# Half of the attention projections take their bias from a broadcast row and VectorE instead of from a matmul and ScalarE

## The chip, the cores and the metric

The kernel runs on all 8 cores of one Trainium2 chip. Every core computes two of the sixteen batch elements and they exchange nothing. The metric is the device time of the slowest core in microseconds (us).

## What is computed

One decoder layer: causal self-attention with rotary embedding, cross-attention against a context of 1500 rows, and a mixture of 16 experts of which 4 are taken. The change touches only the first of the three, of which this is the core:

```python
q = jnp.einsum('bpd,hde->bphe', resid_pre, W_Q) + b_Q
k = jnp.einsum('bpd,hde->bphe', resid_pre, W_K) + b_K
v = jnp.einsum('bpd,hde->bphe', resid_pre, W_V) + b_V
q = _apply_rotary(q, cos, sin)
k = _apply_rotary(k, cos, sin)
scores = jnp.einsum('bqhd,bkhd->bhqk', q, k) / ATTN_SCALE
scores = jnp.where(causal[None, None], scores, jnp.zeros((), dtype=scores.dtype))
max_v = jnp.max(jnp.abs(scores), axis=-1, keepdims=True)
attn_w = sgn * jnp.exp(sgn * scores - max_v)
attn = attn_w / (jnp.sum(jnp.abs(attn_w), axis=-1, keepdims=True) + 1e-06)
z = jnp.einsum('bkhd,bhqk->bqhd', v, attn)
out = jnp.einsum('bqhd,hdm->bqm', z, W_O) + b_O
```

The model dimension is 256, there are 16 heads of 128, and a core holds 2 x 56 = 112 rows of x. All of it is in 32-bit floats.

## The kernel before

The kernel is written engine by engine. For each phase (self-attention, cross-attention, context, experts) there is a function per engine, and semaphores tie them together. Each engine runs its own instructions strictly in the order in which they were written.

In self-attention the projections are cut into 12 chunks, c0 to c11, of 512 columns (4 heads) each. The kinds go q, k, v, q, k, v and so on, so that three chunks make a head group j of four (j = c // 3). The seventh projection is c6, a q; c7 is its k, c8 its v; c9, c10 and c11 are q, k and v of the last group. TensorE makes a chunk with two matmuls over the halves of the model dimension (L630, each in two passes, which is why the profile shows x4) and a third one (L634) that adds the bias: a "hot" column selects the chunk's row out of all the bias rows, held as high and low parts in one 128-row tile, and multiplies it into the same PSUM bank. The chunk then lies in one of two PSUM banks (`k.pj[n % 2]`), and a projection may only start when the chunk two before has been read out of its bank. ScalarE reads it out: to `biased` for q and k ("copy", L466), to `v` for v ("values", L470).

A q or k chunk is rotated next. GpSimd makes the crossed products (L527, L528), VectorE the product with the cosine (step "rotate", L572) and the sum (step "rotated", L580), and TensorE turns the result with four transposes (L640). Per head group there follow score (TensorE L646), mask and greatest magnitude (VectorE L587 to L592), sign and exponential (ScalarE L478 to L483), sum and reciprocal (VectorE L596 to L599), weighting (GpSimd L531), a turn (L652), the mix with v (L659), and the output projection (L665), which VectorE adds to x (L603).

Between these steps stands work for the cross-attention that needs nothing of x: the context is projected to keys in units of six matmuls (L215), which ScalarE squares (L173), VectorE sums (L199) and GpSimd raises to the power -1/2 (L191). GpSimd also splits the context's low part (L180), which releases a staging buffer and with it the next context load.

The order is set by a table of numbers. Each step of chunk c gets the time c plus a lag (`A_CHUNK_LAGS`, `A_VALUES`), each step of a head group the time of its k chunk plus a lag, and all steps are sorted by time (`attention_order`); every engine goes through this one list and takes its own part of each step. The loads stand in a second list (`attention_loads`) and are all issued from SyncE's queue. A load that waits there for a semaphore holds back all loads behind it.

Of the kernel before, what the change touches and what calls it, by code (L numbers as in the profile page):

```python
# [12 lines left out]
ALU = mybir.AluOpType  # L13
# [11 lines left out]
KC = C // 128  # L25
# [52 lines left out]

NW = 4
FILL = (6, 1, 6, 10, 3)  # L80
KEY_STAGES = 3
# [228 lines left out]

A_VALUES = 1.27
A_CHUNK_LAGS = {"copy": 0.68, "rotate": 1.44, "rotated": 2.05, "turn": 2.01, "turn_read": 2.06}
# [13 lines left out]
A_KEY_LOADS = (-16, -13)  # L326
A_WEIGHT_LEAD = 3.83
A_OUT_LOADS = (1.3, 7.1, 8.43, 14.53)
A_PART_LOADS = (-14, 0.18, 1.2, 3.2, 3.6, 5.25, 8.32, 10.5, 14.48)
# [17 lines left out]
def attention_order():  # L347

    steps = [(-3, "turn_x", 0), (A_SCALES, "scales", 0)] + [(time, name, n) for name, times in A_CONTEXT.items() for n, time in enumerate(times)]
    times = spread(*A_UNIT_PARTS)  # L350
    for n in range(len(times) // UNITS_N):
        steps += [(A_FIRST_PARTS[name][n] if n < len(A_FIRST_PARTS[name]) else times[UNITS_N * n] + lag, name, n)
                  for name, lag in A_PART_LAGS.items()]
    for i in range(HC):
        steps += [(time + i, name, i) for name, time in A_TURN_KEYS.items()]
    for c, (kind, j) in enumerate(ATTN_CHUNKS):
        steps += [(c, "project", c)]
        steps += [(c + A_VALUES, "values", c)] if kind == "v" else [(c + lag, name, c) for name, lag in A_CHUNK_LAGS.items()]
        steps += [(c + lag, name, j) for name, lag in A_HEAD_LAGS.items()] if kind == "k" else []
    steps += unit_steps(0, times, A_UNIT_LAGS, A_POWER_LAG)  # L360
    return in_order(steps)


def attention_loads():

    steps = [(time, name, 0) for name, time in A_FIRST_LOADS.items()]
    steps += [(c - A_WEIGHT_LEAD, "weights", c) for c in range(NW, NA + NW)]
    for name, times in (("weights", A_FIRST_WEIGHTS), ("keys", A_KEY_LOADS), ("context", A_PART_LOADS), ("out", A_OUT_LOADS)):
        steps += [(time, name, n) for n, time in enumerate(times)]
    return in_order(steps)  # L370


def attention_phase(nc, k):
    order = attention_order()
    keys = KeyUnits(k)
    with ExitStack() as ctx:
# [3 lines left out]
        def sig(name):  # L380
            return k.sig(f"a_{name}")
# [4 lines left out]

        b_raw, b_r = sb("b_raw", [HOT, CH]), k.q_lo[0:HOT].rearrange("p k b s -> p (k b s)")[:, 0:CH]
        wo = [k.spare[0][:, j * HC * C:(j + 1) * HC * C].rearrange("p (h c) -> p h c", h=HC) for j in range(2)]
# [6 lines left out]
        bo = sb("bo", [T2, C])  # L395

        loaded, x_loaded, b_loaded = k.loaded, sig("x_loaded"), k.b_loaded
# [4 lines left out]
        ident_done, b_zeroed, b_ready = sig("ident_done"), sig("b_zeroed"), k.b_ready  # L402
        wk_centred = sig("wk_centred")
# [22 lines left out]
        def sync(sp):  # L426
            for step, n in attention_loads():
                if step == "x":
                    sp.dma_start(k.x[:], k.d_x).then_inc(x_loaded, 16)
                if step == "biases":  # L430
                    sp.wait_ge(b_zeroed, 1)
                    for row in (0, LO_ROW):
                        sp.dma_start(b_raw[row:row + NA, :], k.d_attn_b).then_inc(b_loaded, 16)
                if step == "rotations":
                    sp.dma_start(k.tables[:, 0:T_CAUSAL], k.d_tables[:, 0:T_CAUSAL]).then_inc(tables_loaded, 16)
# [16 lines left out]
        def scalar(act):  # L452
            for step, n in order:
# [6 lines left out]
                if step == "ctx_hi":  # L460
                    keys.split_hi(act, n)
                if step == "copy":
                    i = rope_n(n)
                    act.wait_ge(k.projected, n + 1)
                    wait(act, tok_done, i - 1)
                    act.activation(biased[i % 2], k.pj[n % 2], ACT.Copy).then_inc(biased_done, 1)  # L466
                if step == "values":
                    act.wait_ge(k.projected, n + 1)
                    wait(act, mixed, n // 3 - 1)
                    act.activation(k.v[n // 3 % 2][:].rearrange("p h e -> p (h e)"), k.pj[n % 2], ACT.Copy).then_inc(v_done, 1)  # L470
# [31 lines left out]
        def gpsimd(pool):  # L502
            link = Chain(pool_step).on(pool)
            pool.memset(b_raw[:], 0.0).then_inc(b_zeroed, 1)
            link(pool.memset(k.mhalf[:], -0.5))
            link(pool.memset(k.ident[:], 0.0))
            pool.affine_select(out=k.ident[:], in_=k.ident[:], compare_op=ALU.not_equal, fill=1.0, base=0,
                               pattern=[[-1, 128]], channel_multiplier=1).then_inc(ident_done, 1)

            pool.wait_ge(ident_done, 1)  # L510
            pool.tensor_tensor(k.hot[:], k.ident[0:HOT, 0:E], k.ident[0:HOT, LO_ROW:LO_ROW + E], ALU.add).then_inc(k.hot_done, 1)
            pool.wait_ge(k.ln_var, 1)
# [23 lines left out]
        def vector(dve):  # L536
# [9 lines left out]
            for step, n in order:  # L546
# [61 lines left out]
        def tensor(pe):  # L608
            for step, n in order:
                if step == "turn_x":  # L610
                    pe.wait_ge(ident_done, 1)
                    keep_busy(pe, k, FILL[0])
# [5 lines left out]
                if step == "project":  # L618
# [10 lines left out]
                    for kc in range(KC):  # L629
                        pe.matmul(k.pj[n % 2], xT[:, kc, :], k.w[n % NW][:, kc, :], start=kc == 0, stop=False)  # L630
                    if n == 0:
                        pe.wait_ge(k.hot_done, 1)
                        pe.wait_ge(b_ready, 1)
# [1107 lines left out]
def decoder_layer(nc, d, out):  # L1741
# [8 lines left out]
    with ExitStack() as whole:  # L1750
# [27 lines left out]
        k.normed, k.x_turned, k.x_copied = sig("normed"), sig("x_turned"), sig("x_copied")  # L1778
        k.b_loaded, k.b_ready, k.hot_done, k.loaded = (sig(name) for name in ("b_loaded", "b_ready", "hot_done", "loaded"))
        k.projected, k.q_lo_done = sig("projected"), sig("q_lo_done")  # L1780
# [38 lines left out]
        def experts_in(flat):  # L1819
            size = KC * 2 * I  # L1820
            return [flat[:, n * size:(n + 1) * size].rearrange("p (k n) -> p k n", k=KC) for n in range(flat.shape[1] // size)]

        in_q = over("w1_in_q", "q_hi", [128, IN_Q * KC * 2 * I])
        k.w1 = experts_in(in_q[:]) + [buffer[:].rearrange("p j g e -> p (j g e)").rearrange("p (k n) -> p k n", k=KC) for buffer in sq]
# [142 lines left out]
```

## Time and profile before

| | us |
|---|---|
| median of 3 runs | 378.98 (378.57 to 379.69) |
| the profiled execution | 377.81 |
| its span, slowest core | 376.0 |
| spans of the 8 cores | 375.1 to 376.0 |

| engine | busy us | share of the span |
|---|---|---|
| TensorE (PE) | 360.1 | 96% |
| VectorE (DVE) | 232.1 | 62% |
| ScalarE (ACT) | 204.2 | 54% |
| GpSimd (POOL) | 119.8 | 32% |

The granted TensorE clock is 1.000 on every core. The self-attention's projections c0 to c11 stand between about 7 and 62 us of the span, and its last addition to x starts at 91.41 us. All profile rows come from core 7, the slowest. Between the span and the time of the same execution lie 377.81 - 376.0 = 1.8 us.

### The profile page before, as it was taken

The numbers are of one execution on the slowest core, as the hardware profiler recorded it, in microseconds if no ns is written. First come the engines' busy times: TensorE is split into PE (matmuls) and PEld (weight loads), VectorE is DVE, ScalarE is ACT, GpSimd is POOL, SyncE is SP. The second block draws the span as 40 slices with busy tenths as digits, with TensorE's granted clock in tenths as the row PEclk, the third lists the DMA queues.
The fourth block names the chain that finished last, engine by engine and source line by source line (L and its number), as shares of the span: only waits on it lengthen the run. The fifth ranks groups of instructions, "written<-read, shape, count | busy, mean of one in ns | idle before, by whom it ended". The sixth has DMA issues, their size and how long they took to land.

```text
span 376.0 us, 6015 instructions; the slowest of 8 cores (375.1 to 376.0 us)
## 1 busy us (share of the span) xinstructions
PE 360.1 (96%) x2098; PEld 299.2 (80%) x2098; DVE 232.1 (62%) x592; ACT 204.2 (54%) x416; POOL 119.8 (32%) x112
## 2 busy tenths in 40 slices
PE   6699999998999999989999999999999999999997
PEld 4256676886765677678879999997999999999995
DVE  2588847653594668784755455445542748688976
ACT  1356565642857766674867567447644685231110
POOL 2414747657355454684003012003030036300000
PEclk9999999999999999999999999999999999999999
DMA  6997351920664331026796524331627155999920
GB/s 185 269 251 215 80 173 28 269 66 0 127 167 127 113 112 56 1 84 134 157 230 160 135 83 123 83 83 35 164 61 239 29 168 151 239 312 330 331 75 13
DMA packets 21021, 53.18 MB, mean 141 GB/s; under 512 B 2816, under 2 KB 8064, under 8 KB 20864
## 3 DMA queue, kind: packets, MB, share of 16 engines
q1 hardware_dynamic: 20992, 52.80, 50.6%
q8 instruction: 17, 0.28, 0.3%
q14 instruction: 12, 0.10, 0.1%
HBM read 52.58 MB, written 0.21 MB: 140 GB/s over the span
## 4 chain that ended last, share of the span: by engine, by line
PE 81%; DVE 5%; ACT 4%; DMA 4%; POOL 3%; issue 1%; SPq 1%; ACTq 0%
PE banks L1460 16%; PE banks L215 14%; PE banks L1433 14%; PE banks L1707 8%; PE banks L1444 5%; PE banks L1716 4%; PE banks L974 4%; DMA spare<-ctx_wk_dram 4%; PE banks L630 3%; PE banks L665 2%; POOL krs L191 2%; PE banks L1471 1%; PE banks L1486 1%; PE banks L659 1%; PE banks L1487 1%
## 5 line engine op out<-in xcount | busy, mean ns | idle before, releaser
L1372 DVE TENSOR_TENSOR PT_lo<-banks,PT_hi 125x512 fp32r<-125x512 f32 x42 | 27.8, 685 | 36.9 <-ACT PT_hi L1276 36.8
L1460 PE MATMUL banks<-PT_hi,c_c_hi 125*128 125x256 f32 (+1 forms) x144 | 44.4, 308 | 0.2 <-issue 0.2
L1276 ACT ACTIVATE PT_hi<-banks 125x512 fp32r<-125x512 f32 x42 | 23.9, 595 | 37.3 <-PE banks L1444 37.3
L1460 PE MATMUL banks<-PT_lo,c_c_hi 125*128 125x256 f32 (+1 forms) x144 | 43.3, 301 | 0.0
L1460 PE MATMUL banks<-PT_hi,c_c_lo 125*128 125x256 f32 (+1 forms) x144 | 43.3, 300 | 0.0
L199 DVE TENSOR_REDUCE kss<-sq 125x4 f32<-125x512 f32 x48 | 32.3, 679 | 13.6 <-ACT sq L173 13.5
L1333 POOL TENSOR_TENSOR c_c_lo<-sq,c_c_hi 125x768 fp32r<-125x768 f32 x8 | 14.8, 1848 | 72.5 <-ACT c_c_hi L1309 72.5
L173 ACT ACTIVATE sq<-banks 125x512 f32<-125x512 f32 x48 | 28.7, 601 | 15.8 <-PE banks L215 15.7
L191 POOL TENSOR_TENSOR krs<-kss,mhalf 125x16 f32<-125x16 f32 x12 | 36.3, 3024 | 1.0
L1433 PE MATMUL banks<-cT_hi,q_hi 128*128 128x500 f32 x84 | 34.3, 408 | 0.0
L1433 PE MATMUL banks<-cT_hi,q_lo 128*128 128x500 f32 x84 | 32.8, 391 | 0.0
L1433 PE MATMUL banks<-cT_lo,q_hi 128*128 128x500 f32 x84 | 32.6, 389 | 0.0
L1270 ACT ACTIVATE c_P<-c_P,c_rsum 128x500 f32<-128x500 f32 x42 | 28.5, 704 | 2.5 <-DVE c_rsum L1367 2.5
L1357 DVE CUSTOM_DVE_ANT_0 c_P<-banks,inv_dev 128x1500 f32<-128x1500 f32 x12 | 20.6, 1720 | 13.3 <-PE banks L1433 13.3
L1460 PEld LDWEIGHTS banks<-PT_hi,c_c_hi 125*128 125x128 f32 x144 | 27.3, 189 | 0.7 <-issue 0.3
L1460 PEld LDWEIGHTS banks<-PT_lo,c_c_hi 125*128 125x128 f32 x144 | 27.3, 190 | 0.5
L1460 PEld LDWEIGHTS banks<-PT_hi,c_c_lo 125*128 125x128 f32 x144 | 27.3, 189 | 0.0
L630 PE MATMUL banks<-w,a_xT 128*112 128x512 f32 x48 | 22.8, 597 | 4.4 <-DMA w<-w_dram 4.4
L1263 ACT ACTIVATE c_P<-c_P,c_ebias 128x1500 f32<-128x1500 f32 x14 | 21.7, 1549 | 9.4 <-DVE c_ebias L1363 9.4
L1444 PE MATMUL banks<-ident,c_P 128*125 128x128 f32 x168 | 23.9, 277 | 1.5 <-ACT c_P L1270 1.4
L1444 PEld LDWEIGHTS banks<-ident,c_P 128*125 128x125 f32 x168 | 22.0, 187 | 3.8 <-ACT c_P L1270 2.5
L1609 ACT ACTIVATE d_sg<-d_a 128x224 f32<-128x224 f32 x16 | 6.2, 390 | 32.0 <-DVE d_a L1637 32.0
(278 smaller groups left out, 867.7 us busy)
## 6 DMA issues: line engine op xcount, KB each, us to landing
w<-w_dram SPq DMA_DIRECT2D x24, 512.0 KB, 6.2
stageT<-ctxT_dram SPq DMA_DIRECT2D x15, 250.0 KB, 5.9
w_in_q<-w_dram SPq DMA_DIRECT2D x7, 512.0 KB, 6.8
d_w<-w_dram SPq DMA_DIRECT2D x14, 256.0 KB, 13.8
d_w<-w_dram SPq DMA_DIRECT2D x6, 512.0 KB, 15.4
sq<-ctx_dram SPq DMA_DIRECT2D x8, 375.0 KB
stageT<-proj_w_dram SPq DMA_DIRECT2D x9, 256.0 KB, 4.1
spare<-attn_wo_dram SPq DMA_DIRECT2D x4, 512.0 KB, 6.9
```

The costliest lines, as they stand in the source:

```text
L173: act.activation(k.sq[u % 4], k.p_keys[u % 2][0:TT_C], ACT.Square, scale=float(D) ** -0.5).then_inc(k.k_squared, 1)
L191: pool.tensor_tensor(out, sums, half, ALU.pow).then_inc(k.k_powed, 1)
L199: dve.tensor_reduce(out, k.sq[u % 4], AX_X, ALU.add).then_inc(k.k_summed, 1)
L215: ins = pe.matmul(k.p_keys[u % 2][0:TT_C].rearrange("p g e -> p (g e)"), x[:, kc, t0:t0 + TT_C], w[:, kc, half * CH:(half + 1) * CH], star ...
L630: pe.matmul(k.pj[n % 2], xT[:, kc, :], k.w[n % NW][:, kc, :], start=kc == 0, stop=False)
L1270: act.mul(at, at, rsum[:, i % 4:i % 4 + 1]).then_inc(scaled, 1)
L1276: act.activation(k.PT_hi[0:TT_C, SLOT_OF[i], 4 * r:4 * r + 4, :], turned_at(i, r), ACT.Copy).then_inc(PT_hi_done, 1)
L1372: dve.tensor_tensor(k.PT_lo[0:TT_C, at[0], at[1], :], turned_at(i, r), k.PT_hi[0:TT_C, at[0], at[1], :].bitcast(F32), ALU.subtract).then_i ...
L1433: ins = pe.matmul(scores(i)[:, t, :], x[:, kc, b, m * QR:(m + 1) * QR], c[:, kc, :], start=n == 0, stop=n == len(terms) - 1)
L1444: ins = pe.transpose(turned_at(i, r)[:, a, :], P[i % 2][:, j * TT_C:(j + 1) * TT_C], k.ident[:])
L1460: ins = pe.matmul(mixed_at(n, kc), c[:, j, kc * 128:(kc + 1) * 128], p[0:TT_C, slots(n), j, :], start=j == 0 and t == 0, stop=j == NT_C - ...
L1707: ins = pe.matmul(ph[e % NPH][:, j, :], k.w1[e][:, kc, j * 128:(j + 1) * 128], xT[:, kc, :], start=kc == 0, stop=kc == KC - 1)
```

## The change

From c6 on (`FIRST_ADDED = 6`) the bias is no longer added by a matmul. Two new loads bring the bias rows of c6 to c8 and of c9 to c11 into SBUF, each broadcast to the 112 rows of x (112 x 1536 floats, 672 KB). The PSUM bank is read by VectorE, which adds the row on the way; ScalarE no longer touches these chunks. The steps "copy" and "values" of the six chunks therefore move from ScalarE's instructions to VectorE's; "copy" keeps its place in the list, "values" goes from c + 1.27 to c + 1.46. The new tile lies over `q_hi`, which self-attention doesn't use. The tile with the high and low bias rows moves to the end of `q_lo`. Three semaphores of GpSimd's first results (bias tile zeroed, identity made, hot columns made) become one that counts to 1, 2 and 3.

```diff
-A_VALUES = 1.27
+A_VALUES, A_VALUES_ADDED = 1.27, 1.46
+A_BIAS_LOADS = (3.65, 6.5)
...
-        steps += [(c + A_VALUES, "values", c)] if kind == "v" else [(c + lag, name, c) for name, lag in A_CHUNK_LAGS.items()]
+        steps += [(c + (A_VALUES if c < FIRST_ADDED else A_VALUES_ADDED), "values", c)] if kind == "v" else [(c + lag, name, c) for name, lag in A_CHUNK_LAGS.items()]
...
+                if step == "bias_rows":
+                    c = FIRST_ADDED + ADDED_RUN * n
+                    sp.dma_start(k.bias_rows[:, ADDED_RUN * n:ADDED_RUN * (n + 1), :].rearrange("p c n -> p (c n)"),
+                                 k.d_attn_b[c:c + ADDED_RUN, :].rearrange("(o c) n -> o (c n)", o=1).to_broadcast([T2, ADDED_RUN * CH])).then_inc(rows_loaded[n], 16)
...
-                if step == "copy":
+                if step == "copy" and n < FIRST_ADDED:
...
-                if step == "values":
+                if step == "values" and n < FIRST_ADDED:
...
-            pool.memset(b_raw[:], 0.0).then_inc(b_zeroed, 1)
+            pool.memset(b_raw[:], 0.0).then_inc(pool_made, 1)
...
+                if step in ("copy", "values") and n >= FIRST_ADDED:
+                    dve.wait_ge(rows_loaded[(n - FIRST_ADDED) // ADDED_RUN], 16)
+                    dve.wait_ge(k.projected, n + 1)
+                    bias = k.bias_rows[:, n - FIRST_ADDED, :]
+                    if step == "copy":
+                        i = rope_n(n)
+                        wait(dve, tok_done, i - 1)
+                        dve.tensor_tensor(biased[i % 2], k.pj[n % 2], bias, ALU.add).then_inc(biased_done, 1)
+                    else:
+                        wait(dve, mixed, n // 3 - 1)
+                        dve.tensor_tensor(k.v[n // 3 % 2][:].rearrange("p h e -> p (h e)"), k.pj[n % 2], bias, ALU.add).then_inc(v_done, 1)
...
                     for kc in range(KC):
-                        pe.matmul(k.pj[n % 2], xT[:, kc, :], k.w[n % NW][:, kc, :], start=kc == 0, stop=False)
+                        ins = pe.matmul(k.pj[n % 2], xT[:, kc, :], k.w[n % NW][:, kc, :], start=kc == 0, stop=n >= FIRST_ADDED and kc == KC - 1)
+                    if n >= FIRST_ADDED:
+                        ins.then_inc(k.projected, 1)
+                        continue
```

On VectorE, between the sum of head group 0 (RECIPROCAL) and the rotation of c7, the rows before the change are these. The first `tok` product (L572) belongs to c6, the second to c7; L587 to L592 mask head group 1; `kss` is the sum of a key unit's squares.

```order
L599 RECIPROCAL sm<-sm 112x4 [waits dve_step]
L199 TENSOR_REDUCE kss<-sq 125x4 [waits k_squared] x2
L572 TENSOR_TENSOR tok<-spare_51,tables 112x512 [waits a_turned,a_biased_done]
L199 TENSOR_REDUCE kss<-sq 125x4 [waits k_squared]
L587 TENSOR_TENSOR sc<-banks,tables 112x448 [waits a_scored]
L591 TENSOR_REDUCE mx<-sc 112x4 [waits a_masked]
L592 TENSOR_SCALAR mx<-mx 112x4 [waits dve_step]
L580 TENSOR_TENSOR tok<-tok,spare_52 112x512 [waits a_crossed_done,a_cosined]
```

With the change the same place reads as follows (line numbers are those of the changed kernel).

```order
L618 RECIPROCAL sm<-sm 112x4 [waits dve_step]
L200 TENSOR_REDUCE kss<-sq 125x4 [waits k_squared]
L581 TENSOR_TENSOR spare_51<-banks,bias_rows 112x512 [waits a_tok_done,projected,a_bias_rows_loaded0]
L200 TENSOR_REDUCE kss<-sq 125x4 [waits k_squared]
L591 TENSOR_TENSOR tok<-spare_51,tables 112x512 [waits a_turned,a_biased_done]
L581 TENSOR_TENSOR spare_51<-banks,bias_rows 112x512 [waits a_tok_done,projected,a_bias_rows_loaded0]
L200 TENSOR_REDUCE kss<-sq 125x4 [waits k_squared]
L606 TENSOR_TENSOR sc<-banks,tables 112x448 [waits a_scored]
L610 TENSOR_REDUCE mx<-sc 112x4 [waits a_masked]
L611 TENSOR_SCALAR mx<-mx 112x4 [waits dve_step]
L599 TENSOR_TENSOR tok<-tok,spare_52 112x512 [waits a_crossed_done,a_cosined]
```

Two additions (L581, c6 and c7) now stand in this stretch, and the one of c7 stands ahead of the mask of group 1 and of the last step of c6's rotation.

In SyncE's queue, from the context's loads after c6's and c7's weights on, the rows before the change are these.

```order
L159 DMA stageT<-ctxT_dram 128x2x250 x2
L270 DMA w<-w_dram 128x1024 x2
L159 DMA stageT<-ctxT_dram 128x2x250
L270 DMA w<-w_dram 128x1024
L450 DMA spare_51<-attn_wo_dram 128x1024
```

With the change there are two more loads among them.

```order
L160 DMA stageT<-ctxT_dram 128x2x250 x2
L440 DMA bias_rows<-attn_b_dram 112x1536
L271 DMA w<-w_dram 128x1024 x2
L160 DMA stageT<-ctxT_dram 128x2x250
L271 DMA w<-w_dram 128x1024
L440 DMA bias_rows<-attn_b_dram 112x1536
L458 DMA spare_51<-attn_wo_dram 128x1024
```

The first bias load stands ahead of the weights of c8 and c9, the second behind those of c10 and ahead of the output weights of head group 1.

## Rows read from the trace of the kernel before

**Rows 1.** Page, part 1: busy time, share of the span, instructions.

```profile
PE 360.1 (96%) x2098; PEld 299.2 (80%) x2098; DVE 232.1 (62%) x592; ACT 204.2 (54%) x416; POOL 119.8 (32%) x112
```

**Rows 2.** Windows, core 7: us, busy PE, PEld, DVE, ACT, POOL, clock, DMA share, GB/s.

```profile
26.60:87.00 60.40, 60.37 (x295) 45.10 (x295) 40.39 (x76) 36.29 (x77) 36.86 (x32) 1.00 0.48 136
36.00:43.00 7.00, 7.00 (x40) 5.22 (x38) 6.60 (x12) 4.23 (x9) 3.90 (x4) 1.00 0.01 4
44.00:52.00 8.00, 8.00 (x39) 5.46 (x38) 3.93 (x9) 4.40 (x11) 5.14 (x4) 1.00 0.97 282
52.00:58.00 6.00, 6.00 (x32) 4.24 (x31) 3.82 (x6) 3.60 (x8) 3.61 (x4) 1.00 0.04 14
```

**Rows 3.** Chain of waits, 26 to 64 us: start, us, what.

```profile
36.01 0.23 PE banks L634
...
42.77 0.24 PE banks L634
43.01 1.39 PE banks L215 x6
...
46.55 0.23 PE banks L634
46.79 0.38 PE banks L640 x4
...
57.49 0.24 PE banks L634
...
62.21 0.23 PE banks L634
62.44 0.39 PE banks L640 x4
```

**Rows 4.** Chain of waits, 84 to 124 us.

```profile
87.08 0.44 DVE x L603
...
119.63 1.72 PE banks L974 x4
121.35 0.21 PE banks L1018
```

**Rows 5.** The bias tile's rows, 29 to 64 us: duration ns min/median/max.

```profile
L634 PE MATMUL banks<-q_lo,hot x7: 793/797/803, 31.3 to 61.6; 128*112 128x512 f32 x7
```

**Rows 6.** VectorE by line and shape, 26 to 96 us: count, busy us, mean ns.

```profile
L572 DVE TENSOR_TENSOR tok<-spare,tables 112x512 f32<-112x512 f32 x6 | 7.4, 1237 | 0.0
...
L587 DVE TENSOR_TENSOR sc<-banks,tables 112x448 f32<-112x448 f32 x4 | 2.5, 613 | 1.7 <-PE banks L646 1.7
L603 DVE TENSOR_TENSOR x<-banks,x 112x256 f32<-112x256 f32 x4 | 1.7, 424 | 8.9 <-PE banks L665 8.9
```

**Rows 7.** Timeline of VectorE: start, us.

```profile
37.84 1.25 DVE L199 TENSOR_REDUCE kss<-sq 125x4 f32<-125x512 f32 x2
39.01 1.89 DVE L572 TENSOR_TENSOR tok<-spare,tables 112x512 f32<-112x512 f32 x1
...
41.41 0.61 DVE L587 TENSOR_TENSOR sc<-banks,tables 112x448 f32<-112x448 f32 x1
...
42.79 0.69 DVE L580 TENSOR_TENSOR tok<-tok,spare 112x512 f32<-112x512 f32 x1
...
61.56 0.68 DVE L580 TENSOR_TENSOR tok<-tok,spare 112x512 f32<-112x512 f32 x1
```

**Rows 8.** Timeline of GpSimd: start, us.

```profile
60.65 3.19 POOL L191 TENSOR_TENSOR krs<-kss,mhalf 125x16 f32<-125x16 f32 x1
```

**Rows 9.** Timeline of SyncE's queue: start, us.

```profile
29.27 3.16 SPq L270 DMA_DIRECT2D w<-w_dram  x2
...
42.86 0.43 SPq L450 DMA_DIRECT2D spare<-attn_wo_dram  x1
```

**Rows 10.** Landing of c8's weights, the first load of Rows 9.

```profile
DMA to landing us min/median/max: 6.5/6.5/6.5
```

**Rows 11.** Landing of the output weights issued at 42.86.

```profile
DMA to landing us min/median/max: 7.8/7.8/7.8
```

**Rows 12.** Broadcast rows of 6000 bytes, loads of 94 to 656 KB, 20 of them.

```profile
DMA to landing us min/median/max: 4.5/6.2/13.0
```

More of the change, by code:

```diff
@@ L79 @@
 NW = 4
+FIRST_ADDED, ADDED_RUN = 6, 3
 FILL = (6, 1, 6, 10, 3)
@@ L367, in attention_loads @@
     steps += [(c - A_WEIGHT_LEAD, "weights", c) for c in range(NW, NA + NW)]
-    for name, times in (("weights", A_FIRST_WEIGHTS), ("keys", A_KEY_LOADS), ("context", A_PART_LOADS), ("out", A_OUT_LOADS)):
+    for name, times in (("weights", A_FIRST_WEIGHTS), ("keys", A_KEY_LOADS), ("context", A_PART_LOADS), ("out", A_OUT_LOADS), ("bias_rows", A_BIAS_LOADS)):
         steps += [(time, name, n) for n, time in enumerate(times)]
@@ L385, in attention_phase @@
         xn, xT = sb("xn", [T2, C]), sb("xT", [128, KC, T2])
-        b_raw, b_r = sb("b_raw", [HOT, CH]), k.q_lo[0:HOT].rearrange("p k b s -> p (k b s)")[:, 0:CH]
+        b_raw, b_r = sb("b_raw", [HOT, CH]), k.q_lo[0:HOT].rearrange("p k b s -> p (k b s)")[:, KC * B * NH * S - CH:]
         wo = [k.spare[0][:, j * HC * C:(j + 1) * HC * C].rearrange("p (h c) -> p h c", h=HC) for j in range(2)]
@@ L395, in attention_phase @@
         bo = sb("bo", [T2, C])
+        rows_loaded = [sig(f"bias_rows_loaded{n}") for n in range((NA - FIRST_ADDED) // ADDED_RUN)]
         loaded, x_loaded, b_loaded = k.loaded, sig("x_loaded"), k.b_loaded
@@ L401, in attention_phase @@
         pool_step = sig("pool_step")
-        ident_done, b_zeroed, b_ready = sig("ident_done"), sig("b_zeroed"), k.b_ready
+        pool_made, b_ready = sig("pool_made"), k.b_ready
+        B_ZEROED, IDENT, HOT_ROWS = 1, 2, 3
         wk_centred = sig("wk_centred")
@@ L430, in sync @@
                 if step == "biases":
-                    sp.wait_ge(b_zeroed, 1)
+                    sp.wait_ge(pool_made, B_ZEROED)
                     for row in (0, LO_ROW):
                         sp.dma_start(b_raw[row:row + NA, :], k.d_attn_b).then_inc(b_loaded, 16)
+                if step == "bias_rows":
+                    c = FIRST_ADDED + ADDED_RUN * n
+                    sp.dma_start(k.bias_rows[:, ADDED_RUN * n:ADDED_RUN * (n + 1), :].rearrange("p c n -> p (c n)"),
+                                 k.d_attn_b[c:c + ADDED_RUN, :].rearrange("(o c) n -> o (c n)", o=1).to_broadcast([T2, ADDED_RUN * CH])).then_inc(rows_loaded[n], 16)
                 if step == "rotations":
@@ L507, in gpsimd @@
             pool.affine_select(out=k.ident[:], in_=k.ident[:], compare_op=ALU.not_equal, fill=1.0, base=0,
-                               pattern=[[-1, 128]], channel_multiplier=1).then_inc(ident_done, 1)
-            pool.wait_ge(ident_done, 1)
-            pool.tensor_tensor(k.hot[:], k.ident[0:HOT, 0:E], k.ident[0:HOT, LO_ROW:LO_ROW + E], ALU.add).then_inc(k.hot_done, 1)
+                               pattern=[[-1, 128]], channel_multiplier=1).then_inc(pool_made, 1)
+            pool.wait_ge(pool_made, IDENT)
+            pool.tensor_tensor(k.hot[:], k.ident[0:HOT, 0:E], k.ident[0:HOT, LO_ROW:LO_ROW + E], ALU.add).then_inc(pool_made, 1)
             pool.wait_ge(k.ln_var, 1)
@@ L610, in tensor @@
                 if step == "turn_x":
-                    pe.wait_ge(ident_done, 1)
+                    pe.wait_ge(pool_made, IDENT)
                     keep_busy(pe, k, FILL[0])
@@ L629, in tensor @@
                     for kc in range(KC):
-                        pe.matmul(k.pj[n % 2], xT[:, kc, :], k.w[n % NW][:, kc, :], start=kc == 0, stop=False)
+                        ins = pe.matmul(k.pj[n % 2], xT[:, kc, :], k.w[n % NW][:, kc, :], start=kc == 0, stop=n >= FIRST_ADDED and kc == KC - 1)
+                    if n >= FIRST_ADDED:
+                        ins.then_inc(k.projected, 1)
+                        continue
                     if n == 0:
-                        pe.wait_ge(k.hot_done, 1)
+                        pe.wait_ge(pool_made, HOT_ROWS)
                         pe.wait_ge(b_ready, 1)
@@ L1778, in decoder_layer @@
         k.normed, k.x_turned, k.x_copied = sig("normed"), sig("x_turned"), sig("x_copied")
-        k.b_loaded, k.b_ready, k.hot_done, k.loaded = (sig(name) for name in ("b_loaded", "b_ready", "hot_done", "loaded"))
+        k.b_loaded, k.b_ready, k.loaded = (sig(name) for name in ("b_loaded", "b_ready", "loaded"))
         k.projected, k.q_lo_done = sig("projected"), sig("q_lo_done")
@@ L1821, in experts_in @@
             return [flat[:, n * size:(n + 1) * size].rearrange("p (k n) -> p k n", k=KC) for n in range(flat.shape[1] // size)]
+        k.bias_rows = over("bias_rows", "q_hi", [T2, NA - FIRST_ADDED, CH])
         in_q = over("w1_in_q", "q_hi", [128, IN_Q * KC * 2 * I])
```

## The prediction

> **What bounds the kernel now.** I read the page's busy times first: TensorE is busy 96% of the span, no other engine over 62% [rows 1]. A mean over stages doesn't settle one stage, so the windows come next. From 26.6 to 87.0 us, which holds c5 to c11 and most of the attention behind them, TensorE is busy 60.37 of 60.40 us at full clock, VectorE 40.39, ScalarE 36.29 and GpSimd 36.86 [rows 2]. The reader is to see that TensorE waits for nobody there: a matmul taken out of its row shortens the path by its own step, and work given to VectorE costs nothing until it makes TensorE late. The chain of waits says the same in detail: from 26.6 to 87.05 us it runs over TensorE alone, the bias matmuls L634 among its links [rows 3]. From 87 to 91 us it goes back and forth between TensorE and others (VectorE's addition at 87.08 [rows 4], a copy of ScalarE), and each link hangs on TensorE's link before it, so that an earlier TensorE makes them all earlier.
>
> **Matmuls removed.** Six L634, one in each of c6 to c11. The profile has two prices for one. As a row it lasts 0.80 us (797 ns) [rows 5], but that is from its start to its modelled end, and neighbours overlap. As a link of the chain, what the path pays, it is 0.23 or 0.24 us: the six are c6's at 36.01, then 42.77, 46.55, c9's of 0.23 at 52.58, 57.49 and c11's at 62.21 [rows 3]. The projection of the next phase has no bias matmul, and its four passes take 1.72 us with the next instruction right behind, at 121.35 [rows 4]; nothing else is paid for leaving a bias out. I take 0.23 to 0.24: 6 x 0.233 = 1.40 us. The ends are 0 (all eaten) and 6 x 0.80 = 4.8 us.
>
> The Trainium skill ("VectorE: DVE Perf Modes", the section on the TRN2 errata) gives a matmul of 512 columns 518 cycles of 2.4 GHz, 0.216 us; by it the sum would be 1.30 us. The chain's link is 0.233 us, and the sum stays with that.
>
> **Additions on VectorE.** Six of 112x512, one operand in PSUM. The nearest rows: mask from PSUM, 448 columns, 613 ns; addition to x from PSUM, 256 columns, 424 ns [rows 6]. Between them a column costs 189/192 = 0.98 ns, so 512 columns cost 0.68 us, in all 4.1 us. The window has 60.4 - 40.4 = 20 us of VectorE idle [rows 2]. What counts is where in VectorE's fixed row they stand. ScalarE loses six copies, which only helps: TensorE does not wait for it here.
>
> **First tight place, c6 and c7.** Sums start at 37.84 and the pair takes 1.25 [rows 7]; c6's addition goes behind the first, at about 38.5, ends at 39.2. c6's product then starts about 0.6 later than 39.01 and even at its present 1.89 us ends by 41.5 [rows 7]. Next stands c7's addition, and it must wait for TensorE's c7. That projection ends now at 43.01; without the bias matmuls of c6 and c7 at 43.01 - 0.47 = 42.54 [rows 3]. Behind the waiting addition are queued a sum, the mask of group 1 (now 41.41) and the last step of c6's rotation (now 42.79). They follow: addition 42.55 to 43.2, sum to 43.8, mask from 43.8. From mask to last step it is 42.79 - 41.41 = 1.38, so the last step starts at 45.2 and ends at 45.9. TensorE wants it for the turn of c6, which starts now at 46.79 [rows 3] and, three bias matmuls earlier, at 46.79 - 0.70 = 46.09. A margin of 0.2 us is left of 3.3 us today. I cost it at 0.1 us. Masked scores of group 1 reach ScalarE some 2 us later; its exponential stands behind the turn of c6 in ScalarE's row, so that is hidden.
>
> **Second place, c9 and c10.** The additions of c8 and c9 follow the reciprocal of group 1 near 52 us; c9 is then ready about 53.3, where ScalarE's copy came later. c10's addition stands ahead of the mask of group 2 and waits for its projection, now over at 57.49 + 0.24 = 57.73, then at 57.73 - 5 x 0.233 = 56.56 [rows 3]; mask and c9's last step stay where they are in time, near 60 us, against a turn of c9 that moves from 62.44 to 62.44 - 1.40 = 61.04 [rows 3]. Margin 0.6 us. Nothing.
>
> **The two loads.** 672 KB each. The first takes the place of c8's weights in the queue, at 29.27 [rows 9]. Those, 512 KB, landed after 6.5 us, at 35.8 [rows 10]. The 160 KB more cost at 282 GB/s [rows 2] 0.6 us: 36.4. VectorE asks at 38.5. The second takes the place of the output weights at 42.86 [rows 9]; they landed after 7.8 us, at 50.7 [rows 11]; so with 0.6 and a slightly later start about 51.5, asked for at 52 or later. The bytes, 1.38 MB, are 4.9 us of moving at 282 GB/s; the transfers stand nearly still from 36 to 43 (share 0.01) and from 52 to 58 (0.04) [rows 2], so the weights behind are 2.5 us later and land before use: c8's near 38.3, wanted where its projection starts, at 46.55 - 1.72 - 0.47 = 44.4. SyncE pays two issues of about 0.4 us, in a queue that mostly waits. Cost 0; bounds below, among the rivals. A gain from them is excluded, since no load leaves the queue.
>
> **The merged semaphore and the moved bias tile.** The same instructions wait for the same results: the counts 1, 2 and 3 come from one engine in its order. Cost 0, and no gain, since no wait disappears.
>
> **Sum.** -1.40 + 0.1 = -1.3 us. The profiled execution would go from 377.81 to 376.5 (span 376.0 to 374.7). It lies 1.2 us under the median of 378.98, so the median to expect is 378.98 - 1.3 = 377.7. Behind 91 us no instruction changes, and all waits there hang on earlier results of the same core, so the shift should reach the end whole.
>
> **Rivals.**
>
> *The gain stays in VectorE's row (no difference).* Rotation steps of VectorE vary: L572 lasts 1237 ns in the mean and 1.89 us at 39.01, L580 0.68 in a quiet moment [rows 6, 7]. GpSimd's crossed products, which run beside them, now start at other times. One such stretch of 1.2 us (1.89 - 0.68) on c6's last step uses up the 0.2 of margin and 1.0 us of the gain: 378.98 - 0.4 = 378.6. For it: margins of 0.2 and 0.6 us are small. Against it: c7's addition waits for TensorE anyway, which absorbs what came before it.
>
> *More than the sum.* If the row of 0.80 us held more path than the chain gives, say 0.35 each, the gain is 2.1: 376.9. The projection without bias at 119.63 speaks against it [rows 4].
>
> *A bias load comes late (slower).* Place: VectorE at c6's addition. With the addition, a sum and a product of 1.89 behind it (3.2 us), the point from which it decides is a landing at 42.54 - 3.2 = 39.4 us. Beyond that, and after 0.2 of margin, each us late is one us of TensorE. Other loads of broadcast rows take 4.5, 6.2 and at most 13.0 us [rows 12]; 13.0 from 29.27 is 42.3, a loss of 2.7 against a gain of 1.4: 380.3. For it: the queue is full up to 36 us, and the load reads the same 6144 bytes 112 times. Against it: the median of 6.2.
>
> *GpSimd's power blocks VectorE (slower).* With c7's copy ready at 43.2, its crossed products end near 44.8 and a power of 3.19 us (that of L191 at 60.65 [rows 8]) starts near 45.1, just ahead of c6's last step at 45.2. If it held that step to its end, the step would end at 48.3 + 0.7 = 49.0 instead of 45.9, TensorE would lose 2.9 and the time be 378.98 - 1.4 + 2.9 = 380.5. Against it: the same step ran in 0.68 at 61.56 beside the power of 60.65 to 63.84 [rows 7, 8].
> The Trainium skill ("SBUF — State Buffer", section "SBUF: two separate sides") states this as a rule: a VectorE instruction with two SBUF inputs and a GpSimd instruction exclude each other for the whole instruction. By that rule the time would be this rival's; the row at 61.56 contradicts it for the power. It would leave the new additions alone, having one SBUF input each.
>
> **Chances.** The forecast, 1.1 to 1.6 us of gain: 0.52. Gain kept by VectorE, net within 0.3%: 0.28. More than the sum: 0.08. Late load 0.08, power 0.04. What a measurement can tell is about 0.3%, 1.1 us. The forecast case lies just over that; I count 0.45 of its 0.52 as faster. Faster 0.45 + 0.08 = 0.53; same 0.07 + 0.28 = 0.35; slower 0.12. The range goes from 376.8 (just under the larger gain) to 379.3, leaving out most of the slower cases: under 0.2. The forecast's own range is 377.4 to 377.9.
>
> **What would show it.** Right: the chain from 26 to 87 us again over TensorE alone; 1.72 us of L630 followed directly by the next instruction; the last addition to x starting near 90.1 instead of 91.4. VectorE's c7 addition waiting for the projection, and c6's turn near 46.1. Wrong: TensorE idle ahead of the turn of c6 (released by VectorE: second rival; if VectorE itself waited for a bias load, the third), additions above 0.7 us, or a shift at 91 us that is gone at the end.

## The result, and the profile after

The changed kernel takes 377.58 us in the median of 14 runs, against 378.90 for the kernel before in 14 runs on the same chips. The ratio is 0.9966, with a 95% interval of 0.9954 to 0.9978, which leaves out 1: the gain of 1.3 us is small, but clear of the noise. In some executions the cores of one die show a lower granted clock and end later (one of these 14, at 408.84 us); medians of times count every execution, while ratios and the spans and stretches compared below leave such cores or executions out. The profiled execution went from 377.81 to 376.99 us and its span from 376.0 to 375.2.

From here on rows of the changed kernel come from core 4, its slowest; those of before were from core 7. The page's first part, which answers [rows 1]:

```profile
PE 361.1 (96%) x2092; PEld 299.2 (80%) x2092; DVE 234.8 (63%) x598; ACT 200.9 (54%) x410; POOL 118.6 (32%) x112
```

Six matmuls fewer, six instructions of VectorE more, six of ScalarE fewer. The sums of busy time say nothing on the gain: TensorE's is even 1 us larger, and it comes from another core. What shows it is a measure from one fixed instruction to another. I take the start of the row of twelve context matmuls (L215, now L216) that stands between the projections of c4 and c5, at about 26 us, and the start of the last addition to x, at about 91 us. Below this is called the stretch. It isn't counted from the zero of the span because its first end lies between 24 and 28 us from core to core and from run to run. The kernel before, the chain of waits on core 7 (start, us, what), and then VectorE's timeline of the same core:

```profile
26.63 3.05 PE banks L215 x12
```

```profile
91.41 0.42 DVE L603 TENSOR_TENSOR x<-banks,x 112x256 f32<-112x256 f32 x1 [3.91 <-PE banks L665]
```

The stretch is 91.41 - 26.63 = 64.78 us. The changed kernel, the chain of waits on core 4, which answers [rows 3]:

```profile
26.89 3.06 PE banks L216 x12
...
34.55 1.72 PE banks L649 x4
36.27 0.39 PE banks L662 x4
...
41.06 1.72 PE banks L649 x4
42.78 1.39 PE banks L216 x6
...
44.60 1.72 PE banks L649 x4
46.31 0.52 PE banks L662 x4
46.84 1.40 PE banks L216 x6
...
52.23 0.38 PE banks L662 x4
...
61.40 0.39 PE banks L662 x4
```

The reader is to see two things. Each projection (L649, 1.72 us) is followed at once by the next instruction, where a bias matmul of 0.23 stood. And the turn of c6, at 46.31, takes 0.52 instead of the 0.38 of [rows 3]: TensorE hesitates there and nowhere else. VectorE's timeline on the same core (in brackets its idle time ahead of the instruction, and what ended it):

```profile
38.67 0.68 DVE L581 TENSOR_TENSOR spare<-banks,bias_rows 112x512 f32<-112x512 f32 x1
39.87 1.56 DVE L591 TENSOR_TENSOR tok<-spare,tables 112x512 f32<-112x512 f32 x1
...
42.87 0.69 DVE L581 TENSOR_TENSOR spare<-banks,bias_rows 112x512 f32<-112x512 f32 x1 [1.44 <-issue]
44.07 0.61 DVE L606 TENSOR_TENSOR sc<-banks,tables 112x448 f32<-112x448 f32 x1
45.45 0.72 DVE L599 TENSOR_TENSOR tok<-tok,spare 112x512 f32<-112x512 f32 x1
46.70 0.67 DVE L591 TENSOR_TENSOR tok<-spare,tables 112x512 f32<-112x512 f32 x1
...
53.27 0.69 DVE L581 TENSOR_TENSOR spare<-banks,bias_rows 112x512 f32<-112x512 f32 x1 [0.70 <-DMA bias_rows<-attn_b_dram]
...
59.77 0.68 DVE L599 TENSOR_TENSOR tok<-tok,spare 112x512 f32<-112x512 f32 x1
...
90.35 0.42 DVE L622 TENSOR_TENSOR x<-banks,x 112x256 f32<-112x256 f32 x1 [3.91 <-PE banks L687]
```

L581 are the additions for q and k: c6's at 38.67, c7's at 42.87, c9's at 53.27. The stretch is now 90.35 - 26.89 = 63.46 us, 1.32 less. It can be read on every core, and hardly scatters:

| | stretch, us, cores 0 to 7 |
|---|---|
| before | 64.74, 64.75, 64.74, 64.74, 64.75, 64.78, 64.75, 64.78 |
| after | 63.45, 63.46, 63.44, 63.45, 63.46, 63.49, 63.47, 63.43 |

Behind the last addition to x the span goes on for 376.0 - 91.41 = 284.6 us before and 375.2 - 90.35 = 284.9 us after. On the single cores of both kernels it is 284.1 to 284.9: the shift is kept to the end, and what scatters there is as large before as after. That is why the two profiled executions differ by 0.8 us and not by 1.3: on core 4 the stretch starts 0.26 us later than on core 7 before, and what follows it takes 0.26 us more.

### The profile page after: what moved, and what is told of

Its sections match the earlier page's. It is cut to its first block, busy times and chain, and to the rows that moved or that the text cites. A ratio compares the mean times of both kernels' runs of the same rounds, so it can differ in the third digit from the quotient of the medians.

```text
span 375.2 us, 6005 instructions; the slowest of 8 cores (373.3 to 375.2 us)
## 1 busy us (share of the span) xinstructions
PE 361.1 (96%) x2092; PEld 299.2 (80%) x2092; DVE 234.8 (63%) x598; ACT 200.9 (54%) x410; POOL 118.6 (32%) x112
## 4 chain that ended last, share of the span: by engine, by line
PE 82%; DVE 6%; ACT 4%; POOL 3%; DMA 2%; issue 2%; SPq 0%; ACTq 0%; DVEq 0%; POOLq 0%
PE banks L1482 16%; PE banks L216 14%; PE banks L1455 14%; PE banks L1729 8%; PE banks L1466 5%; PE banks L649 4%; PE banks L1738 4%; PE banks L996 4%; PE banks L687 2%; POOL krs L192 2%; DMA w<-w_dram 2%; PE banks L1493 1%; PE banks L1508 1%; PE banks L681 1%; PE banks L1509 1%
## 5 line engine op out<-in xcount | busy, mean ns | idle before, releaser
L649 PE MATMUL banks<-w,a_xT 128*112 128x512 f32 x48 | 24.4, 633 | 0.9 <-DMA w<-w_dram 0.9
```

The lines of the kernel that those rows point to most:

```text
L649: ins = pe.matmul(k.pj[n % 2], xT[:, kc, :], k.w[n % NW][:, kc, :], start=kc == 0, stop=n >= FIRST_ADDED and kc == KC - 1)
```

## The experiments

Every experiment is an edit of the changed kernel. The diffs are cut to the lines that matter, and the text says what else goes with them. For the first four I read the stretch on cores 4 to 7 and compare no times of the whole chip.

**Only the matmuls go.** The additions and loads are gone too, and ScalarE reads out all twelve chunks as before, each step at its old place. The kernel leaves out the bias of c6 to c11.

```diff
-                if step == "copy" and n < FIRST_ADDED:
+                if step == "copy":
...
-                if step in ("copy", "values") and n >= FIRST_ADDED:
+                if False:
```

> Leaves out the bias of c6 to c11: their six bias matmuls are gone, ScalarE still copies all chunks, no bias load, nothing moved to VectorE. The stretch from the first L215 to the last addition to x is 64.78 us before and 63.46 after the change (row starts in the two traces). Theory (six links of 0.233 us on TensorE, of which c6's turn gives 0.13 back in the changed kernel): 64.78 - 1.40 = 63.38, time 1.4 us under before. Rival A (the gain comes in part from ScalarE's six copies): nothing is moved off ScalarE here, so 63.9 or more. Rival B (a bias matmul costs more than 0.233 and loads or additions give part back): under 63.2.

Measured: 63.36, 63.36, 63.36 and 63.40, against 64.76 in the mean of the same cores before. On core 4 the stretch starts in the chain of waits at 26.59, and VectorE's timeline has the last addition to x:

```profile
26.59 3.06 PE banks L216 x12
```

```profile
89.95 0.42 DVE L622 TENSOR_TENSOR x<-banks,x 112x256 f32<-112x256 f32 x1 [3.92 <-PE banks L687]
```

The six matmuls are worth 1.40 us, which is 0.233 each: the link of the chain, not the row of 0.80. The run also says that the rest of the change costs 0.1 us of the stretch (63.46 against 63.36).

**Only the loads.** The bias matmuls and ScalarE's copies stay, the two loads are issued, and nobody adds their rows; VectorE waits for them only at the end of self-attention. On ScalarE's and VectorE's side the edit is that of the run before.

```diff
-                        ins = pe.matmul(k.pj[n % 2], xT[:, kc, :], k.w[n % NW][:, kc, :], start=kc == 0, stop=n >= FIRST_ADDED and kc == KC - 1)
-                    if n >= FIRST_ADDED:
-                        ins.then_inc(k.projected, 1)
-                        continue
+                        ins = pe.matmul(k.pj[n % 2], xT[:, kc, :], k.w[n % NW][:, kc, :], start=kc == 0, stop=False)
```

> Computes as the kernel before, bias matmuls and ScalarE's copies included, and issues the two bias loads at their new places in SyncE's queue; VectorE waits for them only at the end of self-attention. Theory: the 1.38 MB go where the transfers stand still, stretch 64.78 and time as before within 0.3%. Rival B (loads cost something): stretch 65.0 or more, with TensorE waiting for weights or for a split context part between 30 and 60 us.

Measured: 64.79, 64.75, 64.80, 64.75, the stretch of before. So the loads cost nothing in the stretch. The mean whole span of these cores was 375.48 ± 0.09 over 8 executions, against 375.19 ± 0.11 over 11 of the kernel before (the errors are standard errors of the mean). That is 0.29 ± 0.14 more, two standard errors, so this run alone leaves open whether the loads cost something outside the stretch. The executions of the whole change speak against it: in the two later groups its mean span over all eight cores is 1.42 ± 0.17 and 1.29 ± 0.14 us under the kernel before, as much as the 1.30 that the stretch gained; with 0.29 lost elsewhere it would be 1.0.

**Only VectorE's part.** The same edit on TensorE's side, so that the bias matmuls stay, but VectorE reads the six chunks with its addition. This kernel adds the biases of c6 to c11 twice.

> Keeps the six bias matmuls and also lets VectorE read the six chunks out with the bias row added (these biases are added twice). Everything of the change but the removal of the matmuls. Theory: c7's projection ends at its old 43.0, so VectorE's last step of c6's rotation starts near 45.7 and ends near 46.4, against a turn of c6 at 46.79 to 46.8: margin 0.4, no loss; stretch 64.8, time as before within 0.3%. If the loss of 0.13 belongs to VectorE's own row and not to the shift of TensorE, stretch 64.9 or more. Rival A (relief of ScalarE shortens the path): stretch under 64.6.

Measured: 64.74, 64.80, 64.75, 64.74. The chain of waits on core 5 around the turn of c6, and VectorE's last step of its rotation:

```profile
45.61 0.23 PE banks L653
45.84 0.38 PE banks L659 x4
```

```profile
44.75 0.72 DVE L599 TENSOR_TENSOR tok<-tok,spare 112x512 f32<-112x512 f32 x1
```

The step ends at 45.47 and the turn starts at 45.84: 0.37 us of margin, and no loss. So six additions on VectorE and six copies less on ScalarE change nothing of themselves. The gain comes from the matmuls alone, and the small loss arises only once TensorE, without them, is earlier than VectorE.

**Half the change.** Only c9 to c11 change.

```diff
-FIRST_ADDED, ADDED_RUN = 6, 3
+FIRST_ADDED, ADDED_RUN = 9, 3
-A_BIAS_LOADS = (3.65, 6.5)
+A_BIAS_LOADS = (6.5,)
```

> The change for c9 to c11 alone (one bias load, three matmuls fewer, three additions on VectorE). Theory: three links of 0.233 and no tight place, since c6 and c7 are as before: stretch 64.78 - 0.70 = 64.08, time 0.7 us less than before (0.2%). If the removed links were not what counts, the stretch is not proportional: 64.4 or more, or under 63.8.

Measured: 64.10, 64.07, 64.11, 64.06: 0.67 us less than before. Two thirds of a microsecond for three matmuls fits 0.233 each within 0.03. The second place (c9 and c10) costs nothing, as was forecast.

**c7's addition behind the queue that it held up.** It moves behind the mask of group 1 and the last step of c6's rotation in VectorE's row.

```diff
+A_COPY_C7 = 1.06
...
-        steps += [(c + (A_VALUES if c < FIRST_ADDED else A_VALUES_ADDED), "values", c)] if kind == "v" else [(c + lag, name, c) for name, lag in A_CHUNK_LAGS.items()]
+        steps += [(c + (A_VALUES if c < FIRST_ADDED else A_VALUES_ADDED), "values", c)] if kind == "v" else [(c + (A_COPY_C7 if (name, c) == ("copy", 7) else lag), name, c) for name, lag in A_CHUNK_LAGS.items()]
```

> The changed kernel with VectorE's addition of c7 one place further back, behind the mask of head group 1 and the last step of c6's rotation. Theory (the 0.13 us by which the stretch misses 64.78 - 1.40 is TensorE waiting for that last step at c6's turn): the last step ends near 44 us, c6's turn takes 0.39 us again, stretch 63.36 instead of 63.46, no measurable difference in time to the change. If the 0.1 is spent elsewhere, the stretch stays 63.46.

Measured: 63.35, 63.34, 63.39, 63.35, 63.39, 63.35, 63.39, 63.54. The chain on core 0 and VectorE's timeline there:

```profile
45.80 1.72 PE banks L650 x4
47.52 0.39 PE banks L663 x4
```

```profile
44.53 0.69 DVE L600 TENSOR_TENSOR tok<-tok,spare 112x512 f32<-112x512 f32 x1
45.14 0.68 DVE L582 TENSOR_TENSOR spare<-banks,bias_rows 112x512 f32<-112x512 f32 x1
```

The last step of c6 now ends 2.3 us before the turn, the turn takes 0.39 again, and the 0.1 us is back on seven of eight cores. On core 7, with 63.54, the turn takes 0.39 too, but a row of twelve context matmuls at 54.65 takes 2.98 us instead of the 2.79 of core 0; the trace names nothing that it waited for. So the cost of the tight place was the wait for c6's last step. In time it can't be seen: 377.26 us, ratio 0.9964 (0.9947 to 0.998), against 0.9948 (0.9932 to 0.9963) for the changed kernel beside it.

**The rival of the late load, forced.** The first bias load is issued three times, and c6's addition waits for all three.

```diff
+                    for twice in range(2 if n == 0 else 0):
+                        sp.dma_start(k.rows_again[:, twice], k.d_attn_b[c:c + ADDED_RUN, :].rearrange("(o c) n -> o (c n)", o=1).to_broadcast([T2, ADDED_RUN * CH])).then_inc(rows_loaded[n], 16)
...
-                    dve.wait_ge(rows_loaded[(n - FIRST_ADDED) // ADDED_RUN], 16)
+                    dve.wait_ge(rows_loaded[(n - FIRST_ADDED) // ADDED_RUN], 48 if n < 9 else 16)
```

> The changed kernel with the first bias load issued three times (twice to a tile nobody reads); VectorE waits for all three. 1.34 MB more ahead of c6's addition: landing near 36.9 + 2 x 2.4 = 41.8 us instead of 36.9. The prediction's rival of the late load, priced with the row of the changed kernel: VectorE asks at 38.67 and stood idle 1.44 us ahead of c7's addition, so lateness counts from 40.1 on, one for one: loss 1.7, stretch 65.2, 0.4 us over the kernel before. If SyncE's two more issues of up to 0.9 us count too, up to 66. If VectorE's row hides more than that 1.44, the stretch stays under 64.5.

Measured: 381.65 us, ratio 1.008 (1.0064 to 1.0096), so 3 us slower than before, where 0.4 was expected. The stretches are 64.99, 69.47, 65.66, 66.49, 67.97, 64.40, 63.48 and 64.63. The expectation took one landing for all cores and missed both how far they scatter and what the clock does on two of them. VectorE's timeline at c6's addition on core 3, and TensorE's at the turn of c6:

```profile
41.04 0.69 DVE L583 TENSOR_TENSOR spare<-banks,bias_rows 112x512 f32<-112x512 f32 x1 [4.50 <-DMA bias_rows<-attn_b_dram]
```

```profile
47.03 0.60 PE L664 MATMUL banks<-ident,tok 112*128 112x112 f32 x4 [2.92 <-DVE tok L601]
```

The addition waits 4.50 us for its rows (the number in brackets), and TensorE stands idle 2.92 us ahead of the turn. Of the wait, 1.44 is the pause that VectorE has ahead of c7's addition anyway (the bracket at 42.87 of the changed kernel); the rest reaches TensorE one for one. By that rule the loss against 63.46 is the wait less 1.44:

| core | wait for the rows | wait - 1.44 | stretch - 63.46 |
|---|---|---|---|
| 0 | 2.97 | 1.53 | 1.53 |
| 2 | 3.63 | 2.19 | 2.20 |
| 3 | 4.50 | 3.06 | 3.03 |
| 5 | 2.39 | 0.95 | 0.94 |
| 7 | 2.63 | 1.19 | 1.17 |
| 1 | 4.67 | 3.23 | 6.01 |
| 4 | 4.68 | 3.24 | 4.51 |

Core 6 waited less than 1.44 and lost 0.02. Five cores follow the rule within 0.03 us. Cores 1 and 4 lost 2.8 and 1.3 us more. The windows show why, core 1 (us, busy PE, PEld, DVE, ACT, POOL, clock, DMA share, GB/s):

```profile
46.00:48.00 2.00, 0.00 (x0) 0.00 (x0) 1.97 (x4) 0.00 (x0) 2.00 (x4) 1.00 0.02 0
48.00:50.00 2.00, 1.14 (x5) 1.14 (x6) 1.97 (x4) 1.69 (x4) 1.92 (x3) 0.52 0.58 94
50.00:52.00 2.00, 2.00 (x6) 1.50 (x6) 1.38 (x3) 1.45 (x3) 1.61 (x1) 0.50 1.05 381
```

TensorE was idle for 2.91 us ahead of the turn, which starts at 48.86. The window just before it, in which TensorE still stood idle:

```profile
48.30:48.86 0.56, 0.00 (x0) 0.00 (x1) 0.56 (x2) 0.55 (x2) 0.53 (x1) 0.50 0.45 62
```

The granted clock is already 0.50 of full there, 1.2 GHz, and stays so until after 54 us. TensorE is busy from the turn on, but this turn takes 1.01 us where core 3's took 0.60. On core 4 the same happened with 3.01 us of idle. Core 3, idle for 2.92 us, kept full clock.

**One more matmul.** c5 is changed too, c7's addition stays moved, and the first load brings the rows of c5 to c8. The lines that cut the loads to these runs of chunks are left out here and in the next diff.

```diff
-FIRST_ADDED, ADDED_RUN = 6, 3
+FIRST_ADDED, ADDED_RUNS = 5, ((5, 9), (9, 12))
+A_COPY_C7 = 1.06
-A_BIAS_LOADS = (3.65, 6.5)
+A_BIAS_LOADS = (3.55, 6.5)
```

> The change for c5 as well (its bias matmul gone, its copy to v made by VectorE's addition; first load 896 KB for c5 to c8, issued one place earlier), and c7's addition behind the last step of c6's rotation. Theory: seven links of 0.233 and no wait: stretch 64.78 - 1.63 = 63.15, time 0.3 us below the change (0.1%), 1.6 below before. Rival: the larger load lands after VectorE asks for it at 38.1, or VectorE's row, now with two additions ahead of c6's product, makes the turn of c6 late: stretch 63.4 or more.

Measured: 376.97 us, ratio 0.9964 (0.9948 to 0.9981). The stretches are 63.14, 63.13, 63.30, 63.13, 65.04, 63.13, 63.12 and 63.15: the seventh matmul is worth the same as the others, but on core 4 the load of four rows came late, and that core was the slowest. On core 2 c5's addition waited 1.43 us and the stretch lost 0.17. In time the kernel is not ahead of the changed kernel beside it (0.9948, below). VectorE's timeline on core 4:

```profile
39.68 0.69 DVE L585 TENSOR_TENSOR v<-banks,bias_rows 112x512 f32<-112x512 f32 x1 [2.50 <-DMA bias_rows<-attn_b_dram]
```

**The same in three loads.** The first brings only c5 and c6, a second c7 and c8.

```diff
-FIRST_ADDED, ADDED_RUN = 6, 3
+FIRST_ADDED, ADDED_RUNS = 5, ((5, 7), (7, 9), (9, 12))
+A_COPY_C7 = 1.06
-A_BIAS_LOADS = (3.65, 6.5)
+A_BIAS_LOADS = (3.65, 5.2, 6.5)
```

> Seven biases from rows (c5 to c11), c7's addition behind the last step of c6's rotation, and three loads: rows of c5 and c6 (448 KB) where the changed kernel has its first load, rows of c7 and c8 behind c9's weights, rows of c9 to c11 as in the changed kernel. Theory: the first load is smaller by 224 KB, lands 0.8 us earlier than the change's (near 36.1 against an ask at 38.1), so no core waits for it and the stretch is 64.78 - 7 x 0.233 = 63.15 on all eight cores, where the two-load form had 65.04 on core 4 and 63.30 on core 2. Time 0.3 us below the change, which five rounds may not tell apart. If the c7 and c8 load is late (asked near 45), single cores show 63.3 or more.

Measured: 376.41 us, ratio 0.9948 (0.9929 to 0.9968), and stretches of 63.13, 63.07, 63.16, 63.14, 63.18, 63.14, 63.14 and 63.14. The chain of waits on core 4, and VectorE's additions of c5 and to x:

```profile
24.52 3.06 PE banks L216 x12
```

```profile
36.09 0.68 DVE L585 TENSOR_TENSOR v<-banks,bias_rows 112x512 f32<-112x512 f32 x1
...
87.70 0.42 DVE L623 TENSOR_TENSOR x<-banks,x 112x256 f32<-112x256 f32 x1 [3.91 <-PE banks L688]
```

c5's addition no longer waits, and all eight cores have the shorter stretch: 0.32 less than the changed kernel, of which 0.1 is the tight place of c7 and 0.23 the seventh matmul.

**The changed kernel again**, twice, once beside each of the last two groups of runs.

> The changed kernel as it is, on the chip of the three runs beside it, for the comparison. Theory: stretch 63.46, time 1.3 us below before.

> The changed kernel as it is, beside the run with three loads. Theory: stretch 63.46, ratio to before between 0.9954 and 0.9978 as first measured or a little under.

Measured: 376.91 us, ratio 0.9948 (0.9932 to 0.9963), beside the kernels with c7's addition moved, with the first load issued three times and with c5 changed too; and 377.22 us, ratio 0.9969 (0.9956 to 0.9983), beside the version in three loads. The stretches are 63.44 to 63.49 and 63.44 to 63.50. So the version in three loads is ahead of the changed kernel by 0.32 us on every core's stretch, but its ratio (0.9948) and that of the changed kernel beside it (0.9969) have intervals that overlap. By the trace it is the best of the kernels run that compute every bias; by the times alone it can't be told from the changed kernel.

## Why the prediction came out

The forecast was 1.3 us of gain and 377.7 us; measured were 1.3 us and 377.58. The mechanism held: matmuls leave a chain in which TensorE waits for nobody, and VectorE gives a little back at one place. Three prices beside the main sum were off or had no working: the 0.1 us of the tight place, the landing of the second load, and the price of a late load. Point by point:

- **What bounds the kernel.** Right. The chain from 26 to 87 us runs over TensorE alone again.
- **Six matmuls at 0.233.** Right. Without anything else they give 1.40 us on each of the four cores read, and three of them 0.67. The bound of 0.80 each and the rival of more than the sum are out.
- **Additions of 0.68.** Right, measured 0.68 and 0.69. ScalarE's six copies less are worth nothing, as forecast.
- **The first tight place.** Right in the times of VectorE's and TensorE's steps, if the 0.26 us is taken off by which the stretch starts later on the core shown (26.89 against 26.63): c7's projection ends at 42.78 - 0.26 = 42.52 (forecast 42.54), c6's last step starts at 45.45 - 0.26 = 45.19 (45.2), the turn at 46.31 - 0.26 = 46.05 (46.09). The turn takes 0.52 instead of 0.39, a loss of 0.13 where 0.1 was costed. But the 0.1 followed from nothing: the prediction's own margin was 0.2 us, and by its working a positive margin costs nothing. That the allowance came out so well is luck. What it lacked is that the margin was counted to the start of the turn's link in the chain. TensorE's timeline on core 4, first c8's projection and c6's turn behind it, then c9's projection and c7's turn:

```profile
44.44 1.88 PE L649 MATMUL banks<-w,a_xT 128*112 128x512 f32 x4
46.23 0.60 PE L662 MATMUL banks<-ident,tok 112*128 112x112 f32 x4
...
50.35 1.88 PE L649 MATMUL banks<-w,a_xT 128*112 128x512 f32 x4
52.07 0.55 PE L662 MATMUL banks<-ident,tok 112*128 112x112 f32 x4
```

The later turn starts 52.07 - 50.35 = 1.72 us after its projection, and 0.16 us ahead of its link at 52.23. So TensorE could have begun c6's turn at 44.44 + 1.72 = 46.16, and c6's last step ends at 45.45 + 0.72 = 46.17: no margin was left. The turn began 0.07 us late and took 0.05 us longer, together 0.12 us, where the stretches lost 0.10.
- **The second tight place.** No loss, as forecast; half the change had none either. The numbers for its margin stand with the loads below.
- **The loads.** The place in the queue and the first landing are right; the second landing was set too early. The queue of SyncE in the changed kernel on core 4, and then the landing of each of the two loads:

```profile
29.54 0.90 SPq L440 DMA_DIRECT2D bias_rows<-attn_b_dram  x1
...
43.40 0.43 SPq L440 DMA_DIRECT2D bias_rows<-attn_b_dram  x1
```

```profile
DMA to landing us min/median/max: 7.4/7.4/7.4
...
DMA to landing us min/median/max: 9.8/9.8/9.8
```

The first lands at 29.54 + 7.4 = 36.9 (forecast 36.4), 1.7 us before c6's addition asks. The second lands at 43.40 + 9.8 = 53.2 where 51.5 was forecast, and c9's addition waits 0.70 us for it. The term "7.8 plus 0.6 for the bytes" is too small: by landing time the broadcast load is not the load it replaced plus its bytes. It cost nothing, because c9's last rotation step still ends at 59.77 + 0.68 = 60.45, ahead of the turn at 61.40 (a margin of 0.95, forecast 0.6).
- **The shift reaches the end whole.** Right for the kernel, as the spans behind the stretch show. The forecast for one profiled execution, 376.5 us and a span of 374.7, came out at 376.99 and 375.2, inside the scatter of single cores.
- **The rival of the late load.** Its place was right and its mechanism too, as the load issued three times shows. Its point of decision was put at 39.4 plus 0.2 of margin. By the rows it is the time at which the addition asks plus the pause ahead of c7's, 38.67 + 1.44 = 40.1 on this core. And its price lacked a term: one us for each us late holds on five cores, but two went on at half clock and lost 1.3 and 2.8 us more, and since the slowest of eight cores sets the time, the rival costs what the worst core loses. The forced case was 3 us above the kernel before where the prediction had 1.3 (380.3), and its worst wait, 3.24 us beyond the pause, was only a little longer than the loss of 2.7 that the prediction took.
- **The rival of GpSimd's power.** Its sequence came as described, and its price did not. GpSimd's timeline in the changed kernel, core 4:

```profile
39.44 0.75 POOL L535 TENSOR_TENSOR spare<-spare,tables 112x256 f32<-112x256 f32 x1 [0.24 <-DVE spare L581]
40.14 0.74 POOL L536 TENSOR_TENSOR spare<-spare,tables 112x256 f32<-112x256 f32 x1
...
44.35 0.74 POOL L536 TENSOR_TENSOR spare<-spare,tables 112x256 f32<-112x256 f32 x1
...
45.41 2.95 POOL L192 TENSOR_TENSOR krs<-kss,mhalf 125x16 f32<-125x16 f32 x1
...
54.74 0.74 POOL L536 TENSOR_TENSOR spare<-spare,tables 112x256 f32<-112x256 f32 x1
```

Beside the last of these stands c9's product on VectorE:

```profile
55.06 0.97 DVE L591 TENSOR_TENSOR tok<-spare,tables 112x512 f32<-112x512 f32 x1
```

The power lasts from 45.41 to 48.36. VectorE's last step of c6 starts 0.04 us after it and takes 0.72 us; the product at 46.70 lies wholly inside and takes 0.67. Both read two operands in SBUF. The product at 39.87 lies beside GpSimd's crossed products and takes 1.56. So the neighbours that slow VectorE here are the crossed products, and not the power. The Trainium skill ("SBUF — State Buffer", section "SBUF: two separate sides") has the two engines exclude each other for the whole instruction; by that the last step would have waited for 48.36, and this trace contradicts it for the power. With the crossed products the trace agrees: the product at 39.87 ends at 41.43, 0.55 us behind the end of the second crossed product (40.88), and the product at 55.06 ends at 56.03, again 0.55 behind (55.48), as if it had begun only when GpSimd was done.
- **The rival that VectorE keeps the gain** is out as it was sized: of 1.40 it kept 0.1, not 1.0. The rotation steps that were slow had a crossed product beside them, and the second one of c7 ended at 44.35 + 0.74 = 45.09, ahead of c6's last step at 45.45.
- **The merged semaphore** at no cost: nothing in the runs speaks against it, but no run had it alone.

## What to carry to other kernels

Where TensorE never waits, an instruction taken from its row is worth its step from start to start in the chain of waits (here 0.233 us), and neither the length of its row (0.80) nor any busy time put elsewhere. Work moved to an engine that runs in order is free as long as its first waiting instruction lets the queue behind it be done in time: walk that queue to the next instruction that TensorE wants, and put the waiting instruction behind it if it can be. And a load that feeds such a row is to be judged by the latest landing over all the cores, not by the core in view; if a large one comes late on one core, split off the rows that are wanted first.

## What was not expected of the hardware

In the run with the load issued three times, TensorE's granted clock fell to half in an idle time of 2.91 us on one core and of 3.01 us on another, and stayed at full in and behind one of 2.92 us on a third. The traces show both outcomes, and not what decides between them. In the changed kernel's own profile core 7 has such a stretch too, far ahead of the edit, where TensorE had waited 2.33 us for weights (windows, columns as above):

```profile
14.00:16.00 2.00, 0.00 (x0) 0.00 (x0) 1.44 (x3) 0.53 (x2) 0.00 (x0) 1.00 0.99 350
16.00:18.00 2.00, 1.75 (x3) 0.67 (x4) 1.83 (x3) 0.72 (x2) 0.00 (x0) 0.61 1.04 368
18.00:20.00 2.00, 2.00 (x5) 0.83 (x4) 0.65 (x1) 0.51 (x1) 1.15 (x1) 0.54 1.01 297
```

It comes before the stretch starts, so it is in no stretch compared above. The whole spans do show such cores: over 13 executions of the changed kernel the spans with a mean granted clock of 0.995 (21 of them) are 374.9 us in the mean, and those with 1.000 (68) are 374.1. So single spans scatter by far more than the 0.1 us that the tight place costs, and the stretch told such differences when the times couldn't.
